# One block for four phases, with the opening work of a phase inside the last batch of the phase before it

## The chip, the cores and the metric

The kernel runs on one core of one Trainium2 chip. The metric is the time of one execution on the device in microseconds (us), the median over runs. Engines are named as in the profile: PE is TensorE, PEld its weight loads, DVE VectorE, ACT ScalarE, POOL GpSimd, SP SyncE, whose queue issues every DMA of this kernel.

## The reference

Two decoder layers on x of 8 batches x 512 tokens x 256 features, f32, each half followed by a row normalisation:

```python
x = layernorm(x + attn0(x))   # 16 heads of 16, own key and value heads, biases, causal
x = layernorm(x + ffn0(x))    # silu(x Wg) * (x Wu), keep the 2 largest of every 4, then Wd; inner width 1024
x = layernorm(x + attn1(x))   # 16 query heads on 4 key and value heads, no biases, causal
x = layernorm(x + moe1(x))    # 16 experts of width 128, sigmoid router, best 8, weights normalised and x 2.5, and a shared expert of width 256
```

A layernorm here has no learned scale: (x - mean) / sqrt(var + 1e-5).

## The kernel before

The four lines are four phases, in the code a0, f0, a1 and f1, built by `attention_phase` (a0 and a1), `sparse_ffn_phase` and `moe_phase`. Each phase opens its own SBUF tensors, PSUM banks and semaphores in an `ExitStack` and its own `nc.Block()`, in which each engine has a program; all engines meet at the end of a block. A phase reads its input from a DRAM tensor (`stream`) and writes its output to the next one, so a phase starts from loads. Every phase loops over the eight batches with `over_batches` (L192): the body runs for batch 0, in a hardware loop, and peeled for the last ones. The body of batch n also finishes batch n - 1 and prepares batch n + 1.

Products are made with f32 operands split in a high and a low fp32r part (three products instead of one). ACT copies the high part (the conversion rounds), DVE or POOL subtracts to get the low part. This goes for weights once in a phase ("splits") and for activations in each batch. Activations are turned (transposed on PE through an identity) before the projections.

**Attention.** The work of a batch is a hand-made order of 40 slots, `attention_steps` (L239), with one table of slot numbers for each of PE, ACT and DVE (`WIDE_SLOTS` for a0, `SHARED_SLOTS` for a1). Per slot PE makes one unit of key scores (`key_scores`, L928, bank `t`), ACT its exponential (L669, `probs`), and PE and DVE one unit of row scores (`row_scores`, L916, bank `s`) and row maxima (L765), 18 units ahead (`LEAD`). A unit of key scores in PE's order waits for the exponential of two units before. POOL sets the causal blocks to zero (L579). Queries, keys and their parts are packed as `pk` and moved by 25 DMAs (`move_stack`) into the stacks `q_stack` and `k_stack`; the row maximum enters as one more stack row, moved by `move_shift` (L497, two DMAs for each group of four heads, in SP's order). Before batch 0 of a phase, `first_steps` does the turns, projections, moves and the first 18 row maxima alone. The first lines of the phase blank the stacks: DVE and POOL `memset`s, then `ones_row` DMAs. After the last batch follow the values of the last group, the turn of the attention's output, the dense product (L855) and the normalisation (`RowNorm`: statistics on DVE, power on POOL, scale on ACT, L171).

**Sparse FFN.** Two weight sets of four tiles of 128 inner features. Per tile PE makes the gate and the up product (L1349), ACT the silu, DVE the hidden product and the size comparisons (`compare`, `count`), POOL the low part of the masked hidden (L1176), PE the down product (L1380). `split_set` (ACT L1196, DVE L1252) splits the first set before batch 0, the second in tile 1 of it, and `split_down` (L1202, L1259) the down weights in tile 5. `last_steps` (L1131) finishes batch 7. DVE scales in the normalisation (L164).

**MoE.** 18 units (16 experts and the two halves of the shared one), each a gate and an up product (L1768) and, two units later, a down product (L1779). The weights are loaded and split in nine pairs during batch 0, through two raw slots: `split_weights` (ACT, DVE L1641) of pair i + 1 stands at the first unit of pair i, and a load waits until the slot's splits are done. The router's weights go through DRAM: `store_comb`, then four `load_comb` of 512 KB that spread them over partitions.

## Time and profile before

| what | value |
|---|---|
| median of 3 runs | 1888.02 us (1887.86 to 1892.53) |
| the profiled execution | 1888.85 us, span 1887.1 us |
| PE busy | 1721.3 us, 91% of the span |
| DVE, ACT, POOL busy | 64%, 46%, 28% of the span |
| mean granted TensorE clock | 0.947 of full speed |

Busy shares are averages over the span, in which four phases with different balances stand one after the other. The granted clock is a share of 2.4 GHz; 0.50 is the lower level, 1.2 GHz. In the timeline rows a line is start us, us, engine, line, operation, out<-in, shapes and count; in square brackets the engine's idle time before it and what ended that.

### The profile page before, as it was taken

To read this page: it belongs to the slowest core of one execution; us is meant where nothing else is said; L and a number is where in the kernel's file an instruction comes from. 1 tells how busy PE (TensorE), PEld (TensorE's weight loads), DVE (VectorE), ACT (ScalarE), POOL (GpSimd) and SP (SyncE) were. 2 spreads that over 40 slices of the span, in tenths; PEclk is the share of its full clock that TensorE was granted. 3 is DMA by queue.
4 is the path that set the end of the run, shared out by engine and by line. 5 is a ranking of instruction groups with operands and counts; after the bars stand their busy time and mean duration, and the time that the engine had idled before them with its cause. 6 is when DMAs were issued, how large, how long until landed. Compare 5 with 4: busy or idle time off the path is not lost. (4 is left out here: it accounts for less than half of the span.)

```text
span 1887.1 us, 34297 instructions
## 1 busy us (share of the span) xinstructions
PE 1721.3 (91%) x11314; PEld 1306.0 (69%) x11314; DVE 1205.3 (64%) x3639; ACT 865.4 (46%) x1507; POOL 527.0 (28%) x666
## 2 busy tenths in 40 slices
PE   5999999993999998479999999589999999999997
PEld 3566566652788887455656665378888888888887
DVE  4788788872789988558878887145444434344343
ACT  1566666663434343136666666334333233333322
POOL 2133232231133333302222223113333323233232
PEclk8899999997999999669999999679999999999999
DMA  4334433313010210133333331253212321122210
GB/s 108 92 92 103 102 99 100 89 33 134 12 35 33 67 33 23 60 92 83 91 82 91 89 80 35 79 169 117 68 57 68 114 68 68 59 67 81 85 72 12
DMA packets 104487, 143.46 MB, mean 76 GB/s; under 512 B 10952, under 2 KB 72664, under 8 KB 104296
## 3 DMA queue, kind: packets, MB, share of 16 engines
q1 hardware_dynamic: 104336, 141.58, 25.7%
q8 instruction: 78, 1.28, 0.3%
q14 instruction: 73, 0.60, 0.1%
HBM read 79.32 MB, written 17.04 MB: 51 GB/s over the span
## 5 line engine op out<-in xcount | busy, mean ns | idle before, releaser
L765 DVE CUSTOM_DVE_ANT_0 a_masked<-a_s,key_mask 128x512 bf16<-128x512 f32 (+3 forms) x1024 | 453.5, 486 | 102.0 <-PE a_s L916 92.0
L669 ACT ACTIVATE a_probs<-a_t 128x512 f32<-128x512 f32 x640 | 358.8, 594 | 181.2 <-PE a_t L928 177.3
L579 POOL TENSOR_SCALAR_AFFINE_SELECT a_probs<-a_probs 128x256 f32<-128x256 f32 (+1 forms) x384 | 173.8, 485 | 604.4 <-ACT a_probs L669 604.4
L916 PE MATMUL a_s<-a_k_stack,a_q_stack 64*128 64x512 f32 (+3 forms) x1024 | 304.8, 380 | 19.4 <-DMA a_k_stack<-a_pk_hi 10.5
L1573 POOL TENSOR_TENSOR f_hT_lo<-f_hidden,f_hT_hi 128x512 fp32r<-128x512 f32 x144 | 186.1, 1293 | 463.8 <-ACT f_hT_hi L1615 463.8
L928 PE MATMUL a_t<-a_q_stack,a_k_stack 64*128 64x512 f32 (+3 forms) x1024 | 276.2, 363 | 6.2 <-ACT a_probs L669 4.1
L928 PEld LDWEIGHTS a_t<-a_q_stack,a_k_stack 64*128 64x128 f32 x1024 | 159.1, 189 | 162.1 <-ACT a_probs L669 89.2
L1699 DVE TENSOR_TENSOR f_silu<-f_silu,f_comb_rows 128x512 f32<-128x512 f32 x128 | 94.4, 737 | 217.2 <-ACT f_silu L1612 215.0
L1615 ACT ACTIVATE f_hT_hi<-f_hidden 128x512 fp32r<-128x512 f32 x144 | 91.0, 632 | 257.8 <-DVE f_hidden L1706 257.8
L916 PEld LDWEIGHTS a_s<-a_k_stack,a_q_stack 64*128 64x128 f32 x1024 | 167.0, 193 | 38.4 <-DVE a_row_max L765 20.8
L945 PE MATMUL a_o<-a_probs,a_v_ones 128*32 128x512 f32 (+3 forms) x2048 | 182.5, 454 | 10.8 <-POOL a_probs L579 10.8
L1779 PE MATMUL f_out<-f_down_hi,f_hT_lo 128*128 128x256 f32 x576 | 161.4, 280 | 0.0
L1779 PE MATMUL f_out<-f_down_hi,f_hT_hi 128*128 128x256 f32 x576 | 160.9, 279 | 0.2 <-POOL f_hT_lo L1573 0.2
L1779 PE MATMUL f_out<-f_down_lo,f_hT_hi 128*128 128x256 f32 x576 | 160.5, 279 | 0.0
L1612 ACT ACTIVATE f_silu<-f_gate 128x512 f32<-128x512 f32 x144 | 85.9, 597 | 142.8 <-PE f_gate L1768 142.7
L1706 DVE TENSOR_TENSOR f_hidden<-f_silu,f_up 128x512 f32<-128x512 f32 x144 | 99.0, 688 | 67.1 <-PE f_up L1768 51.3
L1176 POOL TENSOR_TENSOR f_hT_lo<-f_hidden,f_hT_hi 128x512 fp32r<-128x512 f32 x64 | 90.0, 1437 | 136.8 <-ACT f_hT_hi L1232 136.8
L1779 PEld LDWEIGHTS f_out<-f_down_hi,f_hT_lo 128*128 128x128 f32 x576 | 108.1, 188 | 6.5
L1779 PEld LDWEIGHTS f_out<-f_down_hi,f_hT_hi 128*128 128x128 f32 x576 | 108.2, 188 | 6.0 <-POOL f_hT_lo L1573 0.5
L1779 PEld LDWEIGHTS f_out<-f_down_lo,f_hT_hi 128*128 128x128 f32 x576 | 108.3, 188 | 0.0
L1768 PE MATMUL f_gate<-f_xT_hi,f_gate_hi 128*128 128x512 f32 x288 | 94.3, 409 | 6.1 <-DVE f_down_lo L1641 4.2
L945 PEld LDWEIGHTS a_o<-a_probs,a_v_ones 128*32 128x32 f32 x2048 | 48.3, 111 | 64.0 <-issue 26.5
(186 smaller groups left out, 3469.3 us busy)
## 6 DMA issues: line engine op xcount, KB each, us to landing
f_comb_rows<-comb_rows SPq DMA_DIRECT2D x64, 512.0 KB, 5.4
a_q_stack<-a_pk_hi SPq DMA_DIRECT2D x128, 128.0 KB, 2.7
a_q_stack<-a_pk_lo SPq DMA_DIRECT2D x64, 128.0 KB, 2.6
a_k_stack<-a_pk_hi SPq DMA_DIRECT2D x64, 128.0 KB, 2.7
stream<-a_normed SPq DMA_DIRECT2D x16, 512.0 KB, 3.0
f_x_in<-stream SPq DMA_DIRECT2D x16, 512.0 KB, 5.4
f_x_res<-stream SPq DMA_DIRECT2D x16, 512.0 KB, 3.9
a_x_in<-_attn_hidden_states_dram SPq DMA_DIRECT2D x8, 512.0 KB, 3.9
```

The lines of the kernel that those rows point to most:

```text
L579: return nc.gpsimd.affine_select(out=blocks, in_=blocks, compare_op=ALU.is_ge, fill=0.0, base=0, pattern=[[0, count], [1, P]], channel_mul ...
L669: nc.scalar.activation(probs[g % 2][:, pair, unit, :], t_bank[u % 2][:], ACT.Exp, scale=SCALE).then_inc(exp_done, 1)
L765: last = nc.vector.tensor_tensor_reduce(masked[u % 2][:, col:col + keys], s_bank[u % 2][:, col:col + keys], k.key_mask[:, S - keys:], 1.0, ...
L916: last = nc.tensor.matmul(s_bank[u % 2][:, col:col + keys], q[:, qt * P:(qt + 1) * P], key[:, 0:keys], start=i == 0, stop=True, skip_group ...
L928: last = nc.tensor.matmul(t_bank[u % 2][:, col:col + queries], key[:, kt * P:(kt + 1) * P], q[:, kt * P:], start=i == 0, stop=True, skip_g ...
L945: last = nc.tensor.matmul(o_bank[j * 2 * HD:(j + 1) * 2 * HD, kt * P:], v_ones[par][:, kt, (g * GH + j) // GQA, :], probs[g % 2][:, u // U ...
L1573: nc.gpsimd.tensor_tensor(hT[1][i % RING][:], hidden[i % 2][:], hT[0][i % RING][:].bitcast(F32), ALU.subtract).then_inc(lo_done, 1)
L1615: nc.scalar.activation(hT[0][i % RING][:], hidden[i % 2][:], ACT.Copy).then_inc(hi_done, 1)
L1699: nc.vector.tensor_tensor(silu[i % 2][:], silu[i % 2][:], comb_rows[pair % SLOTS][:, i % 2, :], ALU.mult).then_inc(scaled, 1)
L1706: nc.vector.tensor_tensor(hidden[i % 2][:], silu[i % 2][:], up_bank[i % 2][:], ALU.mult).then_inc(h_done, 1)
L1768: last = nc.tensor.matmul(bank[:], left, right, start=j == 0, stop=j == len(terms) - 1)
L1779: last = nc.tensor.matmul(out_bank[t // 2][:, t % 2 * H:(t % 2 + 1) * H], hT[a][i % RING][:, tokens], down[b][:, i, :], start=i == 0 and a ...
```

## The change

All four phases stand in one block. Each phase is built as a `Phase` with one program per engine, and every engine but SP begins a phase's program by waiting for the last normalisation of the phase before (`before.norm.norm_done` = 8). The work that began a phase is cut in pieces, a table `early` says at which slot (attention), tile or tail step (sparse FFN) of which engine each piece stands, and the last batch's order of the phase before has ("lend", slot) steps that run them. `Memory` gives every SBUF tensor a place by hand, so that what is loaded or made early does not overlap with what the phase before still uses; PSUM banks are opened in an order that puts the early work in banks that fall free first.

```diff
+    def lend(self, engine, at, eng):
+        for piece in self.following.get((engine, at), ()):
+            piece(eng)
...
 # attention_steps, at the end of a slot
+        if not has_next:
+            steps.append(("lend", slot))
...
 # sparse FFN: last_steps
-            return [(what, SETS - 1) for what in ("compare", "count", "mask")] + [("down", 0), ("down", 1), ("sum",), ("scale",)]
+        for i, step in enumerate([(what, SETS - 1) for what in ("compare", "count", "mask")]
+                                 + [("down", 0), ("down", 1), ("sum",), ("scale",)]):
+            order += [step, ("lend", TILES + i)]
...
 # f0's pieces, in a0's batch 7 (40 slots)
+    early = {("sync", 0): [load_first]}
+    for i in range((SETS + 1) * FOUR):
+        s, piece = divmod(i, FOUR)
+        early["scalar", 16 + i] = [lambda act, s=s, piece=piece: split_high(act, s, piece)]
+        early["vector", 22 + i] = [lambda dve, s=s, piece=piece: split_low(dve, s, piece)]
+    for c in range(HC):
+        early["tensor", 30 + c] = [lambda pe, c=c: turn_x(pe, 0, c)]
+        early["scalar", 31 + c] = [lambda act, c=c: turn_x_high(act, 0, 0, c)]
+        early["vector", 34 + c] = [lambda dve, c=c: turn_x_low(dve, 0, 0, c)]
...
 # f0's load_first: waits for the first key scores of a0's batch 7
+        sp.wait_ge(before.signals["read"], before.signals["read_count"])
...
 # a1's pieces, in f0's batch 7 (tiles 0 to 7) and its last_steps (8 to 14)
+    early = {("sync", 0): [load_first], ("sync", 1): [move_first], ("scalar", 2): [split_packed_high],
+             ("vector", 3): [split_packed_low]}
+    def lend_front(at, step):
+        early.setdefault(("tensor", at), []).append(lambda pe: front(pe, 0, first_uses, step))
+        if step[0] != "project_v":
+            early.setdefault(("scalar", at + 1), []).append(lambda act: front_high(act, 0, 0, step))
+        early.setdefault(("vector", at + (1 if step[0] == "project_v" else 2)), []).append(
+            lambda dve: front_low(dve, 0, 0, step))
+    for i, step in enumerate(front_steps):
+        lend_front(i + (1 if step[0] == "turn_x" else 3), step)
...
 # attention, SP: stacks are blanked by DMA instead of memsets
+    def blank(sp, par):
+        for stack in (q_stack[par], k_stack[par]):
+            rest = stack[SHIFT_ROW::PARTS].rearrange("p t (r c) -> p (t r) c", c=P)
+            sp.dma_start(rest.bitcast(F32), k.rows[0:HALF // 2, :].unsqueeze(1).broadcast_to(rest.shape)).then_inc(blanked, 16)
+        sp.wait_ge(blanked, (par + 1) * 32)
+        ones = k_stack[par][SHIFT_ROW::HALF].rearrange("p t (r c) -> p (t r) c", c=P)
+        sp.dma_start(ones.bitcast(F32), k.rows[HALF // 2:HALF // 2 + 2, :].unsqueeze(1).broadcast_to(ones.shape)
+                     ).then_inc(k_ones, 16)
+    def sync_program(sp):
+        if before is None:
+            load_first(sp)
+            move_first(sp)
+        blank(sp, 1)
...
             load_x(1)
+        move_shift(0, 0, 0)
...
 # attention: the start of a phase
+        if before is None:
+            for step in front_steps:
+                front(pe, 0, first_uses, step)
+        else:
+            pe.wait_ge(before.norm.norm_done, B)
-            for step in first_steps(front_steps):
+        for step in first_maxima():
...
 # f1's pieces, in a1's batch 7
+    early = {("sync", 0): [load_first], ("sync", 38): [comb_first],
+             ("scalar", 17): [lambda act: scalar_split_weights(act, 0)],
+             ("vector", 22): [lambda dve: vector_split_weights(dve, 0)],
+             ("scalar", 21): [lambda act: scalar_split_weights(act, 1)],
+             ("vector", 34): [lambda dve: vector_split_weights(dve, 1)],
+             ("tensor", 22): [router_turn], ("scalar", 23): [router_high], ("vector", 24): [router_low],
+             ("tensor", 25): [lambda pe: tensor_turn_x(pe, 0, 0, 0)], ("scalar", 26): [lambda act: scalar_turn_x(act, 0, 0, 0)],
...
+             ("tensor", 31): [lambda pe: tensor_logits(pe, 0, 0)], ("scalar", 32): [lambda act: scalar_logits(act, 0)],
+             ("vector", 33): [lambda dve: route(dve, 0)],
+             ("tensor", 37): [lambda pe: tensor_turn_comb(pe, 0)], ("scalar", 38): [lambda act: scalar_turn_comb(act, 0, 0)]}
...
+        phases = (a0, f0, a1, f1)
+        for phase, following in zip(phases, phases[1:]):
+            phase.following = following.early
+        with nc.Block() as block:
```

`load_first` issues on SP's queue: for f0 the two weight sets, x and the down weights (3.5 MB); for a1 x, the three weights, `blank(0)` and the output weights; for f1 the router, x and two pairs of weights. `move_first` is the 25 moves into the stacks, `comb_first` the store and four loads of the routing weights; it stands in SP's order ahead of the load of a1's last residual. In f0's batch 0 and f1's batch 0 the splits that are now lent no longer stand among the tiles. The split of the output weights of an attention stands right behind the wait for the normalisation.

## Rows read from the trace of the kernel before

**Rows 1.** The page: TensorE's busy tenths in 40 equal slices of the span.

```profile
PE   5999999993999998479999999589999999999997
```

**Rows 2.** The page: chain of work that ended last, share by engine.

```profile
PE 32%; DVE 1%; issue 1%; DMA 1%; ACT 0%; SPq 0%; POOL 0%; POOLq 0%; DVEq 0%; ACTq 0%
```

**Rows 3.** Windows: stretch, length, busy us (instructions) by engine, TensorE clock, DMA share, GB/s.

```profile
60.00:390.00 330.00, 323.33 (x2524) 198.92 (x2523) 271.25 (x1083) 218.12 (x402) 95.76 (x183) 0.99 0.38 96
391.00:433.00 42.00, 36.80 (x294) 20.99 (x292) 24.41 (x105) 28.93 (x55) 15.43 (x30) 1.00 0.12 36
452.00:470.00 18.00, 1.97 (x8) 1.57 (x8) 4.78 (x6) 6.58 (x7) 0.00 (x0) 0.50 0.82 292
712.00:748.00 36.00, 34.49 (x195) 29.57 (x194) 31.07 (x56) 12.57 (x18) 12.21 (x9) 1.00 0.09 30
748.00:781.00 33.00, 15.20 (x97) 14.81 (x96) 24.18 (x50) 6.45 (x9) 12.95 (x10) 0.75 0.10 32
781.00:810.00 29.00, 9.97 (x38) 7.78 (x38) 10.80 (x20) 5.08 (x15) 7.06 (x3) 0.62 0.36 102
1152.00:1192.00 40.00, 36.77 (x275) 21.05 (x272) 20.71 (x87) 26.91 (x51) 10.68 (x23) 0.90 0.09 28
1212.00:1234.00 22.00, 8.29 (x36) 7.14 (x37) 6.19 (x26) 3.47 (x8) 0.00 (x0) 0.50 0.40 121
```

**Rows 4.** Timeline around the end of a0 and batch 0 of f0.

```profile
395.95 1.16 SPq L497 DMA_DIRECT2D a_q_stack<-a_shift  x2
...
401.09 0.49 PE L928 MATMUL a_t<-a_q_stack,a_k_stack 64*128 64x512 f32 x1
...
449.44 2.07 ACT L171 ACTIVATE a_normed<-a_summed,a_ln_offset,a_ln_rstd 128x256 f32<-128x256 f32 x4 [8.47 <-POOL a_ln_offset L183]
...
470.63 1.22 PE L1349 MATMUL f_gate<-f_xT_hi,f_gate_hi 128*128 128x512 f32 x2 [8.85 <-DVE f_up_lo L1252]
...
482.89 0.73 PE L1349 MATMUL f_up<-f_xT_hi,f_up_hi 128*128 128x512 f32 x2 [0.75 <-DVE f_hidden L1282]
...
498.91 0.49 PE L1349 MATMUL f_gate<-f_xT_hi,f_gate_hi 128*128 128x512 f32 x1 [2.53 <-DVE f_xT_lo L1263]
```

**Rows 5.** Groups by line and shape, 452 to 500: count, busy, mean ns, idle before.

```profile
L1196 ACT ACTIVATE f_gate_hi<-f_raw_gate 128x512 fp32r<-128x512 f32 x4 | 4.4, 1104 | 0.1
...
L1202 ACT ACTIVATE f_down_hi<-f_raw_down 128x2048 fp32r<-128x2048 f32 x1 | 1.9, 1917 | 0.0
```

**Rows 6.** Timeline around the end of f0 and the start of a1.

```profile
752.57 4.26 DVE L164 TENSOR_SCALAR f_normed<-f_summed,f_ln_mean,f_ln_rstd 128x256 f32<-128x256 f32 x4
...
752.79 5.18 POOL L1176 TENSOR_TENSOR f_hT_lo<-f_hidden,f_hT_hi 128x512 fp32r<-128x512 f32 x4 [2.09 <-ACT f_hT_hi L1232]
...
767.29 0.58 PE L1380 MATMUL f_out<-f_down_hi,f_hT_hi 128*128 128x256 f32 x1 [5.59 <-POOL f_hT_lo L1176]
...
779.89 1.38 DVE L164 TENSOR_SCALAR f_normed<-f_summed,f_ln_mean,f_ln_rstd 128x256 f32<-128x256 f32 x4 [1.12 <-POOL f_ln_rstd L185]
...
816.40 1.33 PE L916 MATMUL a_s<-a_k_stack,a_q_stack 64*128 64x384 f32 x3
...
829.18 0.62 PE L928 MATMUL a_t<-a_q_stack,a_k_stack 64*128 64x512 f32 x1
```

**Rows 7.** Timeline around the end of a1 and batch 0 of f1.

```profile
1184.12 0.51 SPq L547 DMA_DIRECT2D a_x_res<-stream  x1
...
1204.34 0.69 DVE L795 TENSOR_TENSOR a_summed<-a_work,a_x_res 128x512 f32<-128x512 f32 x1 [1.85 <-PE a_work L855]
...
1210.23 2.07 ACT L171 ACTIVATE a_normed<-a_summed,a_ln_offset,a_ln_rstd 128x256 f32<-128x256 f32 x4 [8.46 <-POOL a_ln_offset L183]
...
1234.29 1.20 PE L1768 MATMUL f_gate<-f_xT_hi,f_gate_hi 128*128 128x512 f32 x2
...
1254.65 0.80 PE L1768 MATMUL f_gate<-f_xT_hi,f_gate_hi 128*128 128x512 f32 x1 [4.21 <-DVE f_down_lo L1641]
...
1275.93 0.66 PE L1745 MATMUL f_misc<-ident,f_x_in 128*128 128x128 f32 x4 [1.73 <-DVE f_xT_lo L1646]
```

More of the change, by code:

```diff
@@ L1 @@
+import math
 from contextlib import ExitStack
@@ new lines, in move_part, with move_stack @@
+    def move_part(eng, par, t, stack, first, r, part):
+        tiles = stack.shape[1] // 4
+        eng.dma_start(stack[r::PARTS, t::4, :].bitcast(F32),
+                      pk[part][2 * HD * t:2 * HD * (t + 1), first:first + tiles, :].bitcast(F32)
+                      ).then_inc(stack_in[t // 2], 16)
+    def move_stack(sp, where, par, which, t):
+        if t == 0:
+            counts = []
+            for tile in ((0, 1) if which == "q" else range(2, NPK)):
+                bank, count = where["project", tile]
+                counts.append((bank, count + 1 if isinstance(count, int) else sp.compute_val(count + 1)))
+            for bank, count in counts:
+                wait_apart(sp, work_read[bank], count, k.made)
+            if which == "q":
+                sp.dma_start(q_stack[par][SHIFT_ROW::HALF, :, :].bitcast(F32),
+                             q_stack[par][PARTS + SHIFT_ROW::HALF, :, :].bitcast(F32)).then_inc(stack_in[0], 16)
+        for r, part in enumerate((0, 0, 1) if which == "q" else (0, 1, 0)):
+            if which == "q":
+                move_part(sp, par, t, q_stack[par], 0, r, part)
+            else:
+                move_part(sp, par, t, k_stack[par], 2, r, part)
@@ new lines, in three, with halves, take @@
+    def three(out, lhs, rhs, start=True, stop=True):
+        terms = [(lhs[a](c), rhs[b](c)) for a, b in ((0, 0), (1, 0), (0, 1)) for c in range(HC)]
+        for i, (left, right) in enumerate(terms):
+            last = nc.tensor.matmul(out, left, right, start=start and i == 0, stop=i == len(terms) - 1,
+                                    skip_group_check=True)
+        return last
+    def halves(pair, pick):
+        return [lambda c, h=h: pick(h, c) for h in pair]
+    def take(pe, where, step):
+        bank, before = where[step]
+        reached(pe, work_read[bank], before)
+        return work[bank]
@@ new lines, in split_piece, with split_high @@
+    def split_piece(s, piece):
+        if s < SETS:
+            c, w = divmod(piece, 2)
+            from_raw = raw[w][:, c, s * SET:(s + 1) * SET].rearrange("p (m j) -> p j m", j=FOUR)
+            return from_raw, [half[:, c, s] for half in (gate, up)[w]]
+        at, pair = divmod(piece, 2)
+        return raw_down[:, at, 2 * pair:2 * pair + 2], [half[:, at, 2 * pair:2 * pair + 2] for half in down]
+    def split_high(act, s, piece):
+        if piece == 0:
+            act.wait_ge(w_in[s] if s < SETS else down_in, 32 if s < SETS else 16)
+        from_raw, halves = split_piece(s, piece)
+        last = nc.scalar.activation(halves[0], from_raw, ACT.Copy)
+        if piece == FOUR - 1:
+            last.then_inc(w_hi, 1)
@@ new lines, in gpsimd_program, with body @@
+    def gpsimd_program(pool):
+        if before is not None:
+            pool.wait_ge(before.norm.norm_done, B)
+        def body(n, par, has_prev, has_next):
+            for i in range(UNIT):
+                pool.wait_ge(hi_done, n * UNIT + (i + 1))
+                nc.gpsimd.tensor_tensor(hT[1][i % RING][:], hidden[i % 2][:], hT[0][i % RING][:].bitcast(F32),
+                                        ALU.subtract).then_inc(lo_done, 1)
+                if has_prev and i == STATS_AT:
+                    norm.on_pool(pool, n - 1)
+        over_batches(pool, body)
+        norm.on_pool(pool, B - 1)
@@ new lines, in tensor_turn_comb, with product @@
+    def tensor_turn_comb(pe, m):
+        pe.wait_ge(route_step, (m + 1) * ROUTE_STEPS)
+        for t in range(TT):
+            last = nc.tensor.transpose(misc[0:E, t * P:(t + 1) * P], comb[:, t, :], k.ident[:])
+        last.then_inc(combT_psum, 1)
+    def product(bank, w, par, i):
+        terms = [(w[a][i // PER_LOAD][:, i % PER_LOAD, c, :], xT[b][par][:, c, :]) for a, b in ((0, 0), (1, 0), (0, 1)) for c in range(HC)]
+        for j, (left, right) in enumerate(terms):
+            last = nc.tensor.matmul(bank[:], left, right, start=j == 0, stop=j == len(terms) - 1)
+        return last
@@ new lines, in down_project @@
+    def down_project(pe, m, i):
+        if i == 0:
+            reached(pe, out_read, m * (TT // 2))
+        pe.wait_ge(lo_done, m * UNIT + (i + 1))
+        for t in range(TT):
+            tokens = slice(t * P, (t + 1) * P)
+            for a, b in ((0, 0), (1, 0), (0, 1)):
+                last = nc.tensor.matmul(out_bank[t // 2][:, t % 2 * H:(t % 2 + 1) * H], hT[a][i % RING][:, tokens],
+                                        down[b][i // PER_LOAD][:, i % PER_LOAD, :], start=i == 0 and a == b and t % 2 == 0,
+                                        stop=i == UNIT - 1 and b == 1, skip_group_check=True)
+        last.then_inc(down_psum, 1)
```

2483 lines of the change are left out of this document (1230 added, 1253 removed).

## Prediction

> **What bounds the kernel now.** I began with the forty slices of the span [rows 1]. The reader is to see a TensorE line of nines with four dents: one at the start and one at each of the three places where a phase ends. I then took the chain of work that ended last [rows 2]. It accounts for about 35% of the span only, nearly all of it TensorE in the last phase, and it stops there, because a block ends with all engines meeting and the chain does not reach through that. So the chain names the bound of a phase (TensorE) and says nothing about the seams, and I read these from windows [rows 3]. In the middle of a phase TensorE is busy 323.33 of 330 us; in 452 to 470 us it is busy 1.97 of 18, and in 1212 to 1234 it is busy 8.29 of 22 at a clock of 0.50. A phase is full and a seam is empty. The change is worth what the seams hold, less what the work taken out of them costs in the batch that receives it. That receiving batch matters: in the three last batches TensorE is already busy 36.80 of 42, 34.49 of 36 and 36.77 of 40 us, and ScalarE and VectorE have the room (28.93, 12.57 and 26.91 busy for ScalarE).
>
> I measure each seam from the end of the last normalisation of a phase to the first product that the next phase was waiting to make, since after the change the one follows the other with nothing but a semaphore between.
>
> **First seam, wide attention to sparse FFN.** The last normalisation ends at 449.44 + 2.07 = 451.51 and the first gate product begins at 470.63 [rows 4]: 19.1 us. In batch 0 of the FFN two later stalls, 0.75 and 2.53 us, come from the splits of the second weight set and of the down weights, which stand among VectorE's batch work [rows 4]; with those splits done ahead they go too. Gross: 19.1 + 3.3 = 22.4.
> What comes back in the attention's batch 7: (a) Twelve split pieces on ScalarE, eight of 1.10 us and a down split of 1.92 us in four parts [rows 5], are 10.7 us laid into slots 16 to 27. Forty slots take 42 us, so these twelve take 12.6, and ScalarE is idle for 13.07 of 42 us there [rows 3], 3.9 us in twelve slots. At least 10.7 - 3.9 = 6.8 us must show, because TensorE waits for the exponentials of two slots before; at most all 10.7. I take 7. (b) On SP's queue 3.5 MB of loads go out at the first key scores of the batch, some ten slots ahead of those of the second group at 401.09. The two moves of the shift rows for that group are issued at 395.95 and stand behind them [rows 4]. At the 292 GB/s of the old seam [rows 3] 3.67 million bytes take 12.6 us, from about 392, so the moves land near 404.6 instead of before 401.09: 3.5 us. None if the moves overtake. (c) The same twelve pieces on VectorE are about 10.8 us by the nearest rows (ScalarE's pieces); it has 17.6 us idle in the 42 [rows 3], so they hide, but delay some row maxima: 1 us, between 0 and 1.8. Sum 11.5 (6.8 to 16). Net 10.9 (6.4 to 15.6).
>
> **Second seam, sparse FFN to shared attention.** The normalisation ends at 779.89 + 1.38 = 781.27; the first key scores, with which batch 0 begins, at 829.18 [rows 6]: 47.9 us, in which loads, turns, projections and 25 moves into the stacks were made in a row. The 18 row maxima that run ahead remain: from 816.40 to 829.18 the last 14 of them take 12.8, so 18 take 16.4; with half a microsecond of semaphore 17 (16 to 20, the upper end if the first moves of the shift rows, now behind the blanking of the second stack and a load of 512 KB, land late). Gross: 30.9.
> What comes back: in 781 to 810 TensorE's turns and projections were 9.97 us at a clock of 0.62 [rows 3], 6.2 at full clock. Of them the two turns and two of three projections, 3.7 by my count of their matmuls, stand in the full FFN batch and lengthen it. The others stand in the tail after the last tile. There the tail is now set by VectorE and POOL: TensorE is busy only 15.20 of 33 us [rows 3]. But TensorE keeps its order: the last value projection waits for VectorE's low part of the third projection, which stands behind VectorE's count of the last set, and both down products of the tail stand behind that projection. The first of the two filled the idle time ahead of 767.29 [rows 6]; it now begins after the count, near 771, and the second follows it. I put the end of the tail 9.5 us later, 3.7 of it in line, with 4 (only the in-line part) and 15 as ends (VectorE's lent lows and memset all in line as well). Net 21.4 (30.9 - 9.5), with 12.9 and 27.9 as ends.
>
> **Third seam, shared attention to MoE.** The normalisation ends at 1212.30 and the first gate product begins at 1234.29 [rows 7]: 22.0. In batch 0, 4.21 us go where TensorE waits for the second pair of splits, 1.73 where a turn waits for VectorE, and some 2.2 because TensorE comes out of the 4.21 at the lower clock: one matmul takes 0.80 where two take 0.73 in [rows 4]. With two pairs split ahead, the third pair's loads start at once with both raw slots free and are two units early. Gross 30.1.
> What comes back: TensorE's turns, logits and router were 8.29 us at 0.50 [rows 3], 4.1 at full clock, into a batch with 3.2 us idle; ScalarE's are 3.47 for one pair, about 5.3 with a second, into 13.1 us idle. The residual of batch 7 was issued at 1184.12 and is read at 1204.34 [rows 7]. Now it stands on SP's queue behind the routing weights' store, the wait for it and four 512 KB loads of 7.2 us at 292 GB/s. I see it landing near 1204.4, with no slack. I take 4.1 + 0.9 = 5, between 0 (all in idle time) and 11 (8.3 at the lower clock and the residual 2.7 late). Net 25.1 (19.1 to 30.1).
>
> **The kernel's own start** is reordered only: all projections now precede the row maxima, and the first shift move stands behind the blanking of the second stack. I take 0 between -4 (a value projection no longer between row maxima) and +3.5 (a move as late as in the first seam). Placing memory by hand, the POOL memsets turned into DMAs and the one block cost TensorE nothing that these terms don't have; the memsets' cover, if gone, is the blanking term above.
>
> **Sum.** 10.9 + 21.4 + 25.1 = 57.4 us less. The profiled execution took 1888.85 (span 1887.1), so 1831.4; the median 1888.02 is 0.8 lower, so 1830.6, **1831**. All costs at their lower and upper ends give 73.6 and 38.4 us of gain without the start, 1814 and 1850.
>
> **The Trainium skill on the splits.** On the row: VectorE's scaling of four tiles took 4.26 us at 752.57, with POOL at work beside it from 752.79, and 1.38 at 779.89 with POOL idle [rows 6]. The Trainium skill, "SBUF — State Buffer", section "Who interferes with whom", says that VectorE's second port pair is shared with GpSimd and held exclusively, and with that it speaks against lending splits into batches in which POOL works.
>
> **Rivals.** (A) As above, 0.62: 1831, its own range 1815 to 1845, between the ends worked out. (B) The lent work costs as much as the upper ends, 0.20: the splits on VectorE stretch by 4.26/1.38 = 3.1 while POOL runs, their 10.8 us become 33.5, 15.9 more than VectorE's idle 17.6, so row maxima are late and TensorE with them: 1831 + 15.9 = 1847. With every cost at its upper end it is 1850, and with the start's +3.5 it is 1854. For it: POOL is busy 15.43 of 42 us there. Against: that is a third of the time, and much of the lent work reads PSUM. The rule above is this mechanism; by it alone the time is 1847. (C) The lent work falls into idle time altogether, 0.10: 22.4 + 30.9 + 30.1 = 83.4 less, 1805. For it: ScalarE's and VectorE's idle time; against: TensorE's 34.49 of 36. (D) The pieces sit behind their waits and the seams stay as they are, 0.03: 1888. It needs the loads to start late, and nothing in their waits says so. (E) Slower, 0.05: TensorE drops to its lower clock in the last batches, because each lent piece on ScalarE makes it pause. In 1152 to 1192 it already shows 0.90 [rows 3], and the seams run at 0.50. If both attention batches go at 0.50, 36.80 becomes 73.6 and 36.77 at 0.90 becomes 66.2: 66 more, 1831 + 66 = 1897. It decides from 57 us of full-speed TensorE work run at half speed.
>
> **How the numbers follow.** The predicted time is that of A. The range takes A and B whole, and reaches a little above B's 1854 and down between A's end and C's 1805: 1808 to 1856; what is left out is most of C and all of D and E. About 0.3% is what a measurement of this kernel can tell from no change, 5.7 us. A, B and C are all faster: 0.92. D is the same: 0.03. E is slower: 0.05.
>
> **What the profile after would show.** In the first seam, a gate product within 2 us of the normalisation's end, and in the attention's batch 7 ScalarE's idle time gone between slots 16 and 27 with TensorE waiting for it; key scores of the second group waiting for the shift rows. In the second, row scores at once after the normalisation and key scores some 17 us later; the FFN's first tail product starting near 771 instead of ahead of 767. In the third, no idle time of 4 us in batch 0 of the MoE; the residual's addition waiting for a DMA if the queue is worse than I think. I am wrong if a seam keeps a wait of over 5 us, if a last batch grows by over 16 us, or if the granted clock in a last batch falls under 0.7.

## The result and the profile after

| | before | after |
|---|---|---|
| median of 4 runs each | 1888.65 us | 1872.26 us (1869.39 to 1877.88) |
| the profiled execution | 1888.85, span 1887.1 | 1877.88, span 1876.1 |

The ratio is 0.991, interval 0.988 to 0.993: 16 us less, which is under 2% but clear of the interval. The forecast was 57 us less, and the time lies above the forecast range of 1808 to 1856. The profiled execution is the slowest of the four, so what is read from it adds up to 11 us, not 16.

The page after, TensorE's busy tenths in 40 slices and the chain by engine, answers to [rows 1, 2]:

```profile
PE   4899999998899998779999999799999999999997
...
PE 71%; DVE 13%; issue 6%; ACT 4%; DMA 3%; SPq 2%; POOL 2%; DVEq 0%; ACTq 0%; POOLq 0%
```

The dents of 3, 4 and 5 in [rows 1] are now 8, 7 and 7, but the first slice is a 4 instead of a 5, and the second, and the one behind the first dent, have sunk from 9 to 8. With one block the chain reaches through the whole span, and TensorE holds 71% of it.

To see where the time went, I cut both traces at the same work: the first key scores of an attention batch, the first gate product of an FFN or MoE batch, and the end of a phase's last normalisation. A stretch is the difference of two such starts (the f0 seam: 480.14 less the end of the normalisation at 478.01 + 2.08 = 480.09, that is 0.05).

| stretch, us | before | after | difference | forecast |
|---|---|---|---|---|
| start to first key scores, and a0 batch 0 | 100.19 | 110.87 | +10.7 | 0 |
| a0 batch 7 to last normalisation | 59.83 | 77.76 | +17.9 | +11.5 |
| seam to f0 | 19.11 | 0.05 | -19.1 | -19.1 |
| f0 batch 0 | 28.28 | 26.09 | -2.2 | -3.3 |
| f0 batch 7 to last normalisation | 68.77 | 85.88 | +17.1 | +9.5 |
| seam to a1 | 47.92 | 20.60 | -27.3 | -30.9 |
| a1 batches 0 to 6 | 320.32 | 323.27 | +3.0 | 0 |
| a1 batch 7 to last normalisation | 62.79 | 70.30 | +7.5 | +5 |
| seam to f1 | 21.99 | 0.05 | -21.9 | -22.0 |
| f1 batch 0 | 86.81 | 85.66 | -1.2 | -8.1 |
| f1 after batch 0 | 565.97 | 570.60 | +4.6 | 0 |

The other stretches agree within 0.1. The first and the third seam gave what was forecast, the second 3.6 us less; what was lent to the last batches cost 42.5 instead of 26.0, and the start, which was to cost nothing, 10.7. The +3.0 of a1's batches 0 to 6 belongs to this profile and not to the change: the granted clock stood at 0.50 for 18.2 us of them, before for 10.3, and three kernels below whose edits lie elsewhere (e4, e5, e6; 10.3 to 11.0 us at 0.50) take 320.28 to 320.60, as before.

Timeline after (start us, us, engine, line, operation; in brackets idle time and what ended it) at the start, around the end of a0, around the end of f0, and around the end of a1, answering to [rows 4, 6, 7]:

```profile
39.67 0.61 SPq L532 DMA_DIRECT2D a_q_stack<-rows  x1
...
50.08 0.55 SPq L535 DMA_DIRECT2D a_k_stack<-rows  x1
...
53.12 1.01 PE L1020 MATMUL a_misc<-ident,a_row_max 128*4 128x128 f32 x4 [9.18 <-DMA a_k_stack<-rows]
...
59.81 0.63 PE L984 MATMUL a_t<-a_q_stack,a_k_stack 64*128 64x512 f32 x1
...
414.93 0.79 PE L984 MATMUL a_t<-a_q_stack,a_k_stack 64*128 64x512 f32 x1 [3.13 <-DMA a_q_stack<-a_shift]
...
478.01 2.08 ACT L212 ACTIVATE a_normed<-a_summed,a_ln_offset,a_ln_rstd 128x256 f32<-128x256 f32 x4 [8.82 <-POOL a_ln_offset L224]
...
480.14 1.22 PE L1423 MATMUL f_gate<-f_xT_hi,f_gate_hi 128*128 128x512 f32 x2 [7.08 <-ACT a_normed L212]
...
732.40 0.38 SPq L512 DMA_DIRECT2D a_x_in<-stream  x1
...
737.17 1.11 PE L927 MATMUL a_work<-ident,a_x_in 128*128 128x128 f32 x4 [4.97 <-DMA a_x_in<-stream]
...
770.53 4.22 DVE L205 TENSOR_SCALAR f_normed<-f_summed,f_ln_mean,f_ln_rstd 128x256 f32<-128x256 f32 x4
...
775.40 1.22 PE L899 MATMUL a_work<-a_xT_hi,a_wpk_hi 128*128 128x512 f32 x2 [8.07 <-DVE a_pk_lo L788]
...
783.34 0.63 PE L899 MATMUL a_work<-a_wv_hi,a_xT_hi 128*128 128x64 f32 x2 [1.83 <-DVE a_pk_lo L788]
...
785.92 0.56 PE L1456 MATMUL f_out<-f_down_hi,f_hT_hi 128*128 128x256 f32 x1
...
804.23 1.38 DVE L205 TENSOR_SCALAR f_normed<-f_summed,f_ln_mean,f_ln_rstd 128x256 f32<-128x256 f32 x4 [1.12 <-POOL f_ln_rstd L226]
...
819.52 1.01 PE L1020 MATMUL a_misc<-ident,a_row_max 128*4 128x128 f32 x4 [3.92 <-DMA a_k_stack<-rows]
...
826.21 0.62 PE L984 MATMUL a_t<-a_q_stack,a_k_stack 64*128 64x512 f32 x1
...
1202.57 0.77 SPq L594 DMA_DIRECT2D a_x_res<-stream  x1
...
1211.79 0.69 DVE L850 TENSOR_TENSOR a_summed<-a_work,a_x_res 128x512 f32<-128x512 f32 x1 [1.87 <-PE a_work L899]
...
1256.91 0.67 PE L1825 MATMUL f_misc<-ident,f_x_in 128*128 128x128 f32 x4 [2.72 <-DVE f_xT_lo L1732]
```

Five waits stand here that are new: 9.18 and 3.92 for `rows` (the line of ones of a stack), 3.13 for the shift rows, 4.97 for `a_x_in`, and 8.07 for VectorE's low part. The windows after (stretch, length, busy us of PE, PEld, DVE, ACT, POOL, clock, DMA share, GB/s), answering to [rows 3], show a second loss, a lower granted clock at the start and in the last batches (before, 52 to 73 us had a mean clock of 0.70). Two rows stand for the other differences: 967.30 lies in a1's batches 0 to 6, 1592.00 in the MoE's later ones.

```profile
45.00:53.00 8.00, 0.00 (x0) 0.00 (x0) 0.00 (x0) 0.00 (x0) 0.00 (x0) 0.50 0.48 99
53.00:73.00 20.00, 18.30 (x59) 11.74 (x60) 11.63 (x47) 7.64 (x13) 1.35 (x3) 0.50 0.14 47
...
414.00:421.00 7.00, 6.08 (x29) 2.57 (x33) 2.47 (x11) 2.73 (x5) 1.79 (x1) 0.52 0.05 20
421.00:438.00 17.00, 14.14 (x112) 8.55 (x104) 12.72 (x49) 15.49 (x24) 2.70 (x6) 1.00 0.01 2
438.20:469.00 30.80, 26.69 (x131) 13.90 (x131) 13.92 (x20) 16.13 (x31) 13.28 (x15) 0.50 0.11 35
...
735.00:742.00 7.00, 4.83 (x14) 3.96 (x15) 1.76 (x5) 0.60 (x1) 0.00 (x0) 0.51 0.97 224
...
967.30:974.10 6.80, 6.77 (x28) 3.66 (x29) 4.43 (x15) 2.91 (x5) 1.35 (x3) 0.50 0.24 78
...
1184.60:1189.10 4.50, 4.50 (x29) 4.39 (x25) 0.00 (x0) 0.47 (x1) 0.00 (x0) 0.63 0.34 117
...
1592.00:1595.30 3.30, 3.30 (x10) 2.52 (x9) 2.89 (x20) 1.36 (x2) 0.00 (x0) 0.50 0.01 2
```

In 421 to 438 ScalarE is full (15.49 of 17) and TensorE is not (14.14): there the lent pieces set the pace. In 438 to 469 TensorE is busy 26.69 of 30.8 at half speed.

### The profile page after: what moved, and what is told of

Same layout as the page of the kernel before. It is cut to its first block, busy times and chain, and to the rows that moved or that the text cites. A ratio compares the mean times of both kernels' runs of the same rounds, so it can differ in the third digit from the quotient of the medians.

```text
span 1876.1 us, 34269 instructions
## 1 busy us (share of the span) xinstructions
PE 1743.0 (93%) x11314; PEld 1319.1 (70%) x11314; DVE 1199.8 (64%) x3640; ACT 864.9 (46%) x1510; POOL 512.2 (27%) x659
## 4 chain that ended last, share of the span: by engine, by line
PE 71%; DVE 13%; issue 6%; ACT 4%; DMA 3%; SPq 2%; POOL 2%; DVEq 0%; ACTq 0%; POOLq 0%
PE f_gate L1848 10%; PE f_out L1859 10%; PE f_up L1848 10%; PE a_t L984 10%; PE a_work L899 9%; PE a_o L1001 8%; PE a_s L972 2%; PE a_misc L1020 2%; PE f_out L1456 2%; DVE f_hidden L1393 2%; DVE f_normed L205 1%; SPq L540 1%; ACT a_probs L720 1%; PE a_misc L1013 1%; DVE a_masked L820 1%
## 5 line engine op out<-in xcount | busy, mean ns | idle before, releaser
L972 PE MATMUL a_s<-a_k_stack,a_q_stack 64*128 64x512 f32 (+3 forms) x1024 | 309.1, 384 | 23.2 <-DVE a_row_max L820 10.0
L984 PE MATMUL a_t<-a_q_stack,a_k_stack 64*128 64x512 f32 (+3 forms) x1024 | 283.8, 371 | 11.6 <-ACT a_probs L720 6.4
L984 PEld LDWEIGHTS a_t<-a_q_stack,a_k_stack 64*128 64x128 f32 x1024 | 163.5, 194 | 170.6 <-ACT a_probs L720 91.0
L1001 PE MATMUL a_o<-a_probs,a_v_ones 128*32 128x512 f32 (+3 forms) x2048 | 188.6, 467 | 9.3 <-POOL a_probs L627 9.2
```

Source lines behind the costliest of these rows:

```text
L972: last = nc.tensor.matmul(s_bank[u % 2][:, col:col + keys], q[:, qt * P:(qt + 1) * P], key[:, 0:keys], start=i == 0, stop=True, skip_group ...
L984: last = nc.tensor.matmul(t_bank[u % 2][:, col:col + queries], key[:, kt * P:(kt + 1) * P], q[:, kt * P:], start=i == 0, stop=True, skip_g ...
L1001: last = nc.tensor.matmul(o_bank[j * 2 * HD:(j + 1) * 2 * HD, kt * P:], v_ones[par][:, kt, (g * GH + j) // GQA, :], probs[g % 2][:, u // U ...
```

## The experiments

The theory: the seams are gone, and the loss comes from waits that the new order makes in the lending batches, each at a place that can be mended by itself, with the lower clock behind them. The rivals: the lent work itself fills the batches (then mending waits moves little), and a general cost of the hand-placed memory or of the one block. Of that a0's and f0's batches 1 to 6 show nothing (291.45 and 213.49 us, before 291.49 and 213.58); the MoE's steady batches (+4.6) could. Each ratio below is to the kernel before, measured again beside the run (medians 1891.53 to 1892.33); each stretch is read from one profile.

**e1_ones_wait.** One semaphore counts the ones of both stacks, and the first turn waits for the count of both, though it reads the first stack only. Two semaphores part them; the second is waited for where batch 1 first reads its stack.

```diff
-    k_ones = sem("k_ones")
+    k_ones = [sem("k_ones0"), sem("k_ones1")]
...
-                pe.wait_ge(k_ones, 2 * 16)
+                pe.wait_ge(k_ones[0], 16)
```

> In the changed kernel TensorE stands still for 9.18 us ahead of the first shift turn of a0 and for 3.92 us at the same place in a1, waiting for the row of ones of the second stack. Here that turn waits for the ones of the first stack only, and the second is waited for where batch 1 first reads it. Theory 1, the wait itself is the cost: the first key scores move from 59.81 to about 51 and in a1 from 20.6 us to about 17 us after the normalisation, 12 to 13 us less in all, about 1860. Rival, SP's queue is the cost behind it: SP itself stands in the blanking of the second stack until 50.08 and the shift rows leave only after that, so the key scores come near 56 and, in a1, 3 us earlier: 6 to 7 us less, about 1866.

1865.59 us, ratio 0.986 (0.984 to 0.988). The second-seam stretch is 16.68 (after: 20.60), so there the ones were the whole surplus. At the start the turn now runs at 43.84, but the key scores only at 55.66, as the rival expected (near 56), since something else is late there:

```profile
43.84 1.01 PE L1022 MATMUL a_misc<-ident,a_row_max 128*4 128x128 f32 x4
...
50.07 0.55 SPq L535 DMA_DIRECT2D a_k_stack<-rows  x1
...
51.21 1.55 SPq L583 DMA_DIRECT2D a_q_stack<-a_shift  x2
...
55.66 0.76 PE L986 MATMUL a_t<-a_q_stack,a_k_stack 64*128 64x512 f32 x1 [4.93 <-DMA a_q_stack<-a_shift]
```

SP waits for the blanking of the second stack (until 50.07) and only then issues the first shift rows. Both causes hold at the start, one behind the other.

**e2_shift_first.** e1, and on SP `load_x` and the first `move_shift` ahead of the second stack's blanking.

```diff
             move_first(sp)
-        blank(sp, 1)
...
         load_x(1)
         move_shift(0, 0, 0)
+        blank(sp, 1)
```

> As the kernel with the split wait, and in addition the blanking of the second stack stands behind the first load of x and the first move of shift rows in SP's order. Theory 1 (the queue held what the split wait alone didn't give): the first key scores near 51 to 52 and, in a1, 16 to 17 us after the normalisation: 11 to 13 us less than the changed kernel, about 1860. Rival: the moves of batch 1 now wait for the blanking and batch 0 grows by what was won: about 1866 to 1872.

1857.24 us, 0.982 (0.980 to 0.984). Key scores begin at 49.59, ahead of the 52.05 of before, though a0's batch 0 takes 49.29, still 1.2 above before's 48.14:

```profile
44.62 1.31 SPq L582 DMA_DIRECT2D a_q_stack<-a_shift  x2
...
49.59 0.62 PE L986 MATMUL a_t<-a_q_stack,a_k_stack 64*128 64x512 f32 x1
```

The start is 98.88 us instead of 110.87: the 10.7 are explained, and were no part of the lending. Three later kernels that keep the edit (e8, e9, e10) take 96.83 to 100.76.

**e3_early_x.** a1's loads stood on SP behind the store of a normalisation and f0's last residual; they go out ahead of them, a batch earlier.

```diff
-            if not has_next:
+            if isinstance(n, int) and n == B - 2:
                 phase.lend("sync", 0, sp)
...
-        over_batches(sp, body)
+        over_batches(sp, body, PEELED)
```

> In the changed kernel a1's first load stands on SP's queue behind the store and the residual load that belong to batch 6 of the sparse FFN, goes out 12.7 us into batch 7, and TensorE waits 4.97 us for it and then runs at the lower clock for 6.8 us. Here the loads of a1 stand ahead of that store. Theory: the stall at the first turn goes, with the slow matmuls behind it: 6 to 8 us less from the start of the FFN's batch 7 to its last normalisation (85.9 becomes 78 to 80), about 1865. Rival: SP now stands in the blanking of the first stack when the store is due, the residual comes late and the tail gives it back: within 2 us of 1872.

1863.86 us, 0.984 (0.982 to 0.987). f0's last stretch is 78.83 instead of 85.88 (84.57 to 85.98 in the six profiles without this edit, so 5.7 is the least): the load goes out 9.8 us earlier, and the turn runs without a wait.

```profile
722.64 0.37 SPq L512 DMA_DIRECT2D a_x_in<-stream  x1
...
732.05 0.60 PE L927 MATMUL a_work<-ident,a_x_in 128*128 128x128 f32 x4
```

The gain of 7.05 is more than the wait of 4.97. The turn takes 0.60 here and 1.11 after the wait: the rest was the lower clock (0.51 in 735 to 742). The gain lies among the tiles: up to the end of the last up product batch 7 takes 40.3 us here, 47.6 after and 35.5 before, while the tail behind it stays (38.5 here, 38.3 after, 33.2 before). This profile lies at 1876.96, far above its own median, since in a1's batch 0 (54.60 instead of 45.06), which the edit doesn't touch, the clock was lower. The window of it:

```profile
850.00:874.00 24.00, 23.85 (x149) 15.04 (x147) 13.07 (x56) 11.38 (x21) 4.05 (x9) 0.62 0.19 50
```

and one of the changed kernel:

```profile
856.00:871.00 15.00, 14.72 (x139) 9.61 (x132) 12.02 (x52) 9.73 (x20) 4.05 (x9) 1.00 0.28 75
```

The Trainium skill, "TensorE: Matmul & The Clock Gate", section "Part 1: The HAM clock gate", says that how many matmuls run at the lower level at a kernel's start differs between executions of the same kernel. The two windows, of two kernels with the same code for a1's batch 0, show such a difference later in a kernel. A difference of a few us in a stretch of one profile is therefore read only where several profiles show it.

**e4_stagger.** f0's loads of 3.5 MB in four parts, with the shift rows ahead of the next part.

```diff
-    early = {("sync", 0): [load_first]}
+    early = {("sync", 4): [lambda sp: load_set(sp, 0)], ("sync", 14): [lambda sp: load_set(sp, 1)],
+             ("sync", 17): [load_down], ("sync", 25): [load_first]}
```

> In the changed kernel the six loads of the sparse FFN (3.5 MB) go out together at the first key scores of a0's batch 7, ahead of the shift rows of the second group, whose key scores come 3.2 us late; TensorE's clock then falls to the lower level from 414 to 421. Here they go out in four parts behind the shift rows of each group. Theory: the 3.2 us and about 1.5 us of slow matmuls go, batch 7 up to its normalisation falls from 77.8 to about 73 us: about 1867. Rival: the clock and ScalarE's splits set this batch anyway and the time is moved, not won: 77 us, within 2 us of 1872.

1869.03 us, 0.987 (0.985 to 0.990), an interval that overlaps that of the changed kernel. Its stretch in a0 is 73.96 instead of 77.76 and the wait is gone:

```profile
406.72 1.16 SPq L583 DMA_DIRECT2D a_q_stack<-a_shift  x2
...
411.86 0.49 PE L984 MATMUL a_t<-a_q_stack,a_k_stack 64*128 64x512 f32 x1
```

3.8 us for a wait of 3.13: the queue term was real and about the forecast size (3.5). Five other profiles with a0's lending as in the changed kernel take 76.64 to 77.70, so 2.7 is the least. Up to the batch's 25th key score this kernel is back at before's 15.4 us (after: 20.2).

**e5_tail.** e3, and two moves among a1's lent steps: VectorE makes the low parts of the projections one step earlier, and PE makes both value projections behind the first down product of the tail instead of ahead of it.

```diff
-    for i, step in enumerate(front_steps):
-        lend_front(i + (1 if step[0] == "turn_x" else 3), step)
+    for step, at in zip(front_steps, ((1, 2, 3), (2, 3, 4), (5, 6, 6), (6, 7, 7), (7, 8, 8),
+                                      (11, None, 12), (11, None, 12))):
+        lend_front(step, *at)
```

> As the kernel with a1's loads ahead of the store, and the last lent pieces in another order: the low parts of the three projections stand one step earlier on VectorE (ahead of the last tile's products, of the scale and of the count), and both value projections stand behind the first down product of the tail. Theory: the tail from the last tile to the normalisation was late because TensorE kept its first down product behind the value projections; in the changed kernel TensorE stood 8.07 us in front of the third projection. The down product then begins some 8 us earlier against the last tile, and the tail from the end of the last up product to the last normalisation falls from 38.3 to 31 to 33 us (28.2 before on the same count... 33.2): the FFN's batch 7 and tail go from 85.9 to about 72 to 74 us, and the whole is near 1857. Rival: VectorE's comparisons and mask with POOL's low parts end last whatever TensorE does: the tail keeps 36 to 38 us and the whole is that of the kernel with early loads alone, 1864.

1860.09 us, 0.983 (0.981 to 0.985). f0's last stretch is 73.37, 5.5 less than in e3; the third projection waits 0.89 instead of 8.07, and the first down product runs at 765.16:

```profile
760.61 0.73 PE L899 MATMUL a_work<-a_xT_hi,a_wpk_hi 128*128 128x512 f32 x2 [0.89 <-DVE a_pk_lo L788]
...
765.16 0.36 PE L1455 MATMUL f_out<-f_down_hi,f_hT_hi 128*128 128x256 f32 x1 [2.89 <-POOL f_hT_lo L1301]
```

The tail is 33.1 us (38.5 in e3), as before's 33.2. What is left of f0's lending is 73.37 - 68.77 = 4.6, all of it among the tiles (40.3 against 35.5) and near the 3.7 forecast for the products alone.

**e6_set1_back.** The second weight set's and the down weights' splits back in f0's batch 0, so that ScalarE and VectorE have four lent pieces instead of twelve.

```diff
-    for i in range((SETS + 1) * FOUR):
+    for i in range(FOUR):
```

> Only the first weight set is lent to a0's batch 7 (four pieces on ScalarE and four on VectorE); the splits of the second set and of the down weights go back to the sparse FFN's batch 0, where they stood before. Theory: in the changed kernel ScalarE's pieces took 5 us of batch 7 one by one and VectorE's, with the slower matmuls behind them, some more; with a third of them left batch 7 to its normalisation falls from 77.8 to 71 to 73 us, the FFN's batch 0 grows from 26.1 to about 28.5: 3 to 4 less, about 1868. Rival: the late shift rows and the lower clock set batch 7, not the pieces: 76 to 78 us, and the FFN's batch 0 gives 2 us back: 1873 to 1875.

1870.48 us, 0.990 (0.988 to 0.992): no measurable difference. The stretches moved all the same, as four rows show: the first key scores of a0's last batch, its normalisation, and the first gate products of f0's batches 0 and 1 (after: 402.33, 478.01, 480.14 and 506.23):

```profile
401.15 0.50 PE L984 MATMUL a_t<-a_q_stack,a_k_stack 64*128 64x512 f32 x1
...
468.84 2.07 ACT L212 ACTIVATE a_normed<-a_summed,a_ln_offset,a_ln_rstd 128x256 f32<-128x256 f32 x4 [8.50 <-POOL a_ln_offset L224]
...
470.96 1.22 PE L1429 MATMUL f_gate<-f_xT_hi,f_gate_hi 128*128 128x512 f32 x2 [6.73 <-ACT a_normed L212]
...
501.90 1.22 PE L1429 MATMUL f_gate<-f_xT_hi,f_gate_hi 128*128 128x512 f32 x2 [2.24 <-DVE f_xT_lo L1259]
```

a0's last stretch takes 470.91 - 401.15 = 69.76 instead of 77.76. Batch 0 of f0 takes 30.94 instead of 26.09, and f0's batches 1 to 6 another 1.5. Eight pieces cost 8.0 where they were lent and 6.4 where they had stood: lending them is close to an exchange. Of the 8.0, 3.3 are won by the batch's 43rd key score, and the rest behind it, where the clock is at 0.50 for two stretches of 6.9 and 10.2 us instead of one of 30.7.

**e7_banks** and **e9_align** ask why the MoE's batches 1 to 6 take 482.42 instead of 478.40 (its down products start 120 ns apart, before 117). e7 puts the gate and up products of the changed kernel's f1 back into PSUM banks 0 to 3, as before; the down products go to banks 6 and 7 (2 and 3 after, 4 and 5 before). e9 puts the base of SBUF tensors at a multiple of 64 bytes in e8's kernel.

```diff
-    up1_bank, _ = psum("up1"), psum("spare")
-    out_bank = [psum("out0"), psum("out1")]
-    misc = psum("misc")
-    up_bank = [psum("up0"), up1_bank]
-    gate_bank = [psum("gate0"), psum("gate1")]
+    gate_bank = [psum("gate0"), psum("gate1")]
+    up_bank = [psum("up0"), psum("up1")]
+    misc, _ = psum("misc"), psum("spare")
+    out_bank = [psum("out0"), psum("out1")]
```

```diff
-    Memory(nc, -(-nc.sbuf_base // 32) * 32)
+    Memory(nc, -(-nc.sbuf_base // 64) * 64)
```

> Only the order of the PSUM banks of the MoE is changed, so that gate, up and misc stand in front and the two output banks last. In the changed kernel a down product of the MoE begins every 120 ns in the median where it was 117 before, and a batch takes 79.26 where it took 78.81. Theory, the banks: the spacing returns to 117 and a batch to 78.8, 0.45 us in each of seven batches, about 3 us or 1869. Rival, the new places of weights and activations in SBUF: 120 and 79.26 as in the changed kernel, 1872.

> As the kernel with all four edits (1839.6), and the first place of the hand-made layout is rounded up to 64 bytes and not to 32, so that every operand of the MoE moves by 32 bytes. Before the change the down weights of the MoE began at a multiple of 64 and its down products came every 117 ns; since the change they begin 32 bytes off and come every 120 ns. Theory: with the weights at multiples of 64 the spacing is 117 again and a batch of the MoE takes 78.8 instead of 79.26: 3 us less, about 1836. Rival: the place doesn't matter, 120 and 79.26 stay: 1839.6.

e7: 1871.89, 0.989 (0.988 to 0.991); e9: 1837.77, 0.971 (0.968 to 0.974), e8's time. The groups by line and shape in 1400 to 1600 us (count, busy, mean ns), first e7's, then e9's:

```profile
L1858 PE MATMUL f_out<-f_down_hi,f_hT_hi 128*128 128x256 f32 x177 | 50.1, 283 | 0.0
```

```profile
L1865 PE MATMUL f_out<-f_down_hi,f_hT_hi 128*128 128x256 f32 x180 | 50.7, 282 | 0.0
```

The changed kernel has 282 and before 279, and batches 1 to 6 take 482.61 in e7 and 484.47 in e9, so neither cause holds as it was tested; before's own banks and places as a whole were not tried. f0's down products start 120 ns apart in both kernels. About 1 of the 4 us is the clock: it stood at 0.50 for 6.8 us of these batches before and 10.2 after, and four profiles with 6.8 (e1, e3, e6, e10) take 481.24 to 481.61. The 3 that remain are about what 1296 down products make at some 2.5 ns each (116.8 ns apart at the mean before, 119.3 after); why they start later stays open.

**e8_all.** The four mendings together (e1, e2, e4, e5).

> The split wait with the shift rows ahead of the second blanking, a1's loads ahead of the store, the FFN's loads in four parts behind the shift rows, and the new order of the lent pieces in the FFN's tail, together. If the causes are separate the gains add up: 15 (start and a1's first scores), 7 (a1's loads), 4 to 5 (staggered loads) and 5 to 6 (tail) below 1872: about 1840. Rival: the stalls share one cause, TensorE's lower clock that follows any of them, so that what one edit wins the next can't win again: 1848 to 1853.

1839.58 us, 0.972 (0.971 to 0.974): 52 us below the kernel before beside it, where the change as made gained 16. The gains add up as expected of separate causes (about 1840), and not as of a shared one (1848 to 1853). Start and a0's batch 0 take 100.76, a0's last stretch 73.15, f0's 74.18, the way to a1's key scores 16.61. In a0 the clock still falls, from 414.2 to 417.7 and from 424.4 to 451.8, though TensorE's longest wait from 414 to 451.8 is 1.13 us:

```profile
380.50:424.50 44.00, 39.43 (x309) 23.75 (x305) 33.81 (x143) 34.57 (x59) 11.83 (x22) 0.96 0.29 99
424.50:451.80 27.30, 23.66 (x119) 11.61 (x119) 12.70 (x17) 15.25 (x29) 13.34 (x15) 0.50 0.18 57
```

**e10_spread.** e8, and ScalarE's split pieces one in three slots from slot 11, to see whether it is their density that slows a0's batch 7.

```diff
-        early["scalar", 16 + i] = [lambda act, s=s, piece=piece: split_high(act, s, piece)]
+        early.setdefault(("scalar", high), []).append(lambda act, s=s, piece=piece: split_high(act, s, piece))
...
+    for i, (high, low) in enumerate(zip((11, 14, 17, 20, 23, 26, 29, 32, 33, 34, 35, 36),
+                                        (22, 23, 24, 25, 33, 34, 35, 36, 37, 38, 39, 39))):
```

> As the kernel with all four edits (1839.6), with ScalarE's eight large split pieces one in three slots of a0's batch 7 instead of one in each of eight slots in a row, and VectorE's behind them. There TensorE waited for the exponentials in a row and ran at the lower clock from 424.5 to 451.8. Theory: spread out, a piece falls into ScalarE's idle time, TensorE doesn't pause, the clock holds longer and batch 7 to its normalisation falls from 73.2 to 66 to 69 us: about 1834. Rival: the sum of the pieces counts, not their places, or VectorE's later low parts end last: 72 to 74 us, 1839 or more.

1838.04 us, 0.971 (0.968 to 0.974): not to be told from e8. The stretch in a0 is 69.99, 3.2 less and short of what was expected; f0's batch 0 took 1.4 of it back. The clock is full until 419.60, and falls then as in e8:

```profile
379.50:419.60 40.10, 35.87 (x305) 20.69 (x297) 31.50 (x127) 30.47 (x53) 12.07 (x21) 1.00 0.34 114
419.60:443.50 23.90, 21.98 (x104) 10.43 (x100) 13.93 (x17) 15.36 (x28) 11.73 (x14) 0.50 0.18 55
```

In all three kernels these falls lie within 2 us of a wait of TensorE for ScalarE's exponentials (0.98 us before 438.56 after; 0.88 before 413.79 and 0.98 before 424.97 in e8; 0.99 before 417.94 in e10). But like waits pass with the clock full: 0.88 before 428.44 after, 0.89 before 409.29 in e10, and 0.99 before 424.78 in the kernel before.

Where the batch loses can be read from its 64 key scores, counted from the first and set against before. By the 43rd the changed kernel is 8.3 us late, e8 4.5 and e10 1.8; by the 61st it is 15.9, 12.2 and 9.0. So spreading the pieces won 2.7 us ahead of the fall, of the 13.3 that e8's stretch has over before's (73.15 - 59.83). Between the 43rd and the 61st each of the three loses 7.2 to 7.7 us, nearly all of it with the clock at 0.50. The lent turns and low parts stand in that stretch too, and their share isn't separated from the clock's. Each figure is from one profile.

## Why the prediction was wrong, step by step

- **The seams themselves: right, but for the ones.** The three gaps closed to 0.05, 20.60 and 0.05 us. The second was to be 17; e1 measures 16.68 without the wait for the ones. The half microsecond in that term for a semaphore stood in no row; in the other two seams the product follows after 0.05.
- **The start, "reordered only ... I take 0": the first step that failed.** It cost 10.7, beyond its upper end of 3.5. I had priced the shift row behind the blanking, and looked past the count: a semaphore that both stacks raise makes the first turn wait for the second. e1 and e2 show both, and give the 10.7 back and 1.3 more. The count also made the 3.9 in the second seam.
- **a0's lending, 11.5: 17.9 came.** The queue term (3.5) is measured, 3.8 by e4. The step that failed is the pieces on ScalarE and VectorE (7 and 1), which were sized too small: e6 takes back eight of the twelve, 4 x 1.10 + 1.92 = 6.3 of ScalarE's 10.7 us, and saves 8.0; in proportion all twelve cost 13.6, an estimate from e6, and with the queue that is 17.4 of the 17.9. I let 3.9 us of ScalarE's idle time pay for them, and put the upper end at the pieces' own 10.7. The lower clock, 0.50 for 30.8 us, was rival E's mechanism and not in A's sum. Of the 17.9, 7.6 were lost between the 43rd and the 61st key score, where the clock was 0.50 throughout; how much of that is the clock alone stays open.
- **f0's lending, "3.7 in line": the step that failed most.** 12.1 came among the tiles and 5.0 in the tail (forecast 5.8). I asked what TensorE pays for the products and not when their input lands: the load of `a_x_in` stood on SP behind a store and a residual, and TensorE, in order, behind the load. e3 takes 7.05 off. The tail came as forecast: the last value projection waited for the low part that VectorE makes behind its count (1.83 before 783.34), and the first down product came at 785.92, 18.6 us behind the last up product. The forecast, 771 on before's time, was 23.0 behind it. The 8.07 ahead of 775.40, where VectorE ran its scaling of 4.22 first, lie inside that time. e5 takes 5.5 off.
- **The third seam.** The residual landed in time, as forecast: the addition at 1211.79 waited for TensorE. a1's last batch cost 7.5 instead of 5, within its bounds; the router's logits alone stand in line for 4.5 us, at a clock of 0.63. f1's batch 0 was to give 8.1 and gave 1.2 here, 3.7 to 4.0 in eight of the ten other profiles (82.78 to 83.12). The 4.21 are gone, but a turn now waits 2.72 for VectorE where it waited 1.73, with the clock at 0.50 behind it, and the term counted both and the clock's 2.2 as gained.
- **The MoE's later batches, taken as untouched: +4.6.** About 1 us is the clock of this profile, and some 3 are down products that start later by 2.5 ns each; why they do is open.
- **Rivals.** B's mechanism was VectorE slowed 3.1 times beside POOL. The lent subtractions took 1181 ns (gate) and 1112 ns (up) at the mean, against 1064 and 1062 before, so the slowing did not come at that size, though the time ended above B's range. The Trainium skill, "SBUF — State Buffer", section "Who interferes with whom", has the shared port held exclusively. The scaling agrees again: 4.22 beside POOL's 5.13, 1.38 alone. The subtractions agree too, where POOL's work beside them is long: in e10 two down pieces took 3.71 together, the second of them 2.84 beside a POOL addition of 2.80, while the other three took 0.69 to 0.94. In the changed kernel POOL's operations beside the eight took 0.6 to 1.7 us each, and the longest subtraction 1.40. B's factor came from a row with POOL at work for 5.18, and the shorter operations did not slow VectorE by as much. E came in stretches and not for whole batches. The rows on VectorE beside POOL, first the changed kernel's, then e10's:

```profile
438.63 2.82 POOL L627 TENSOR_SCALAR_AFFINE_SELECT a_probs<-a_probs 128x512 f32<-128x512 f32 x3 [7.36 <-ACT a_probs L720]
...
438.74 1.40 DVE L1249 TENSOR_TENSOR f_gate_lo<-f_raw_gate,f_gate_hi 128x512 fp32r<-128x512 f32 x1
```

```profile
438.51 3.71 DVE L1254 TENSOR_TENSOR f_down_lo<-f_raw_down,f_down_hi 128x512 fp32r<-128x512 f32 x2
...
438.88 2.80 POOL L633 TENSOR_TENSOR a_x_res<-a_x_res,a_b_o 128x1024 f32<-128x1024 f32 x1
```

- **The signs set for a miss**: two last batches grew by over 16 us. The mean clock of the worst one, a0's from 402.33 to 480.09, was 0.73 and so above the sign's 0.7, with 0.50 for 30.8 us of it. No seam kept a wait of over 5 us; the 9.18 stood at the kernel's start, where no sign was set.

The range failed because each term's upper end was an end of work, and the losses that the edits took back were waits: for a count, behind a queue, behind an engine's order. In a0 the work itself was sized too small as well. With the four mended, e8 gains 2.8%, 52 us, where 57 were forecast for the change as made.

## What to carry to other kernels

When work is moved into a full batch, follow for each of its instructions the input back to the queue that loads it and the count that releases it, and price the place in that queue; the product's own time was the small part in f0's last batch (4.6 of 17.1 us). A wait for the count of two transfers is a wait for the later of them (9.18 us at the start), so give each transfer that is needed by itself a semaphore of its own. A closed seam is half of the result: compare the lending stretch before and after, cut at the same work.

## What the runs showed of the hardware

A pause of TensorE cost more than its length: the 4.97 us at 737 cost 7.05, since the clock was 0.51 in 735 to 742. With no pause it was 1.00 in 732 to 742 (e5). In a0's last batch the clock fell to 0.50 for 24 to 31 us near waits of 1 us only, and stayed there while TensorE was busy for 22 to 27 us of them; like waits passed without a fall, so what brings it about isn't settled. Beside POOL's operations of 0.6 to 1.7 us a subtraction of 128x512 took at most 1.40 us (1.06 at the mean before, with POOL idle), and beside one of 2.80 a subtraction took 2.84 where two like it took 0.7. The down products in f1 took 282 ns at the mean instead of 279, and neither other PSUM banks (e7) nor a base at a multiple of 64 bytes (e9) brought the 279 back.
